# Macaron block on eight cores: expert blocks and weights laid out anew, C rows in flight, work moved to the add stage

**Profile.** How to read it: one execution, slowest core, us unless ns; L and a number is a source line. 1 busy time by engine, 2 the same in 40 slices (tenths; PEclk the granted TensorE clock), 3 DMA queues, 4 the chain that set the end, 5 groups by cost and what they waited for, 6 DMA issues and landing times. The chain is left out here.

```text
span 5132.2 us, 57175 instructions; the slowest of 8 cores (5038.6 to 5132.2 us)
## 1 busy us (share of the span) xinstructions
PE 3677.2 (72%) x20064; PEld 1788.5 (35%) x20064; DVE 2017.5 (39%) x2265; ACT 1396.7 (27%) x2300; POOL 919.0 (18%) x799
## 2 busy tenths in 40 slices
PE   4099889995256888898854199999992557676566
PEld 2044344442113555555532044444440223222222
DVE  4111111112438888988855111111113345555433
ACT  3011111110115343633313011111110013677610
POOL 0512222211224000400000522222213120000011
PEclk8599999997557999999976599999996568888877
DMA  8799999984312444444443799999976230000112
GB/s 257 163 186 192 187 185 179 193 173 147 89 68 76 134 138 138 131 137 140 137 160 126 163 189 191 191 192 193 194 151 198 110 79 16 5 5 6 40 59 70
DMA packets 222962, 691.45 MB, mean 135 GB/s; under 512 B 25937, under 2 KB 45617, under 8 KB 222172
## 3 DMA queue, kind: packets, MB, share of 16 engines
q0 software_dynamic: 94272, 323.58, 35.5%
q1 hardware_dynamic: 126108, 355.82, 20.9%
q10 hardware_dynamic: 2304, 8.39, 0.5%
HBM read 794.29 MB, written 148.03 MB: 184 GB/s over the span
## 5 line engine op out<-in xcount | busy, mean ns | idle before, releaser
L488 PE MATMUL me_pm<-me_xT,me_w 128*128 128x512 bf16 x3840 | 878.2, 391 | 150.9 <-ACT me_h L517 68.3
L502 PE MATMUL me_po<-me_w,me_h 128*128 128x512 bf16 x3840 | 860.9, 381 | 47.9 <-issue 29.1
L517 ACT ACTIVATE me_h<-me_pm,me_b 128x512 bf16<-128x512 f32 x480 | 324.5, 687 | 1515.5 <-PE me_pm L488 1370.3
L488 PEld LDWEIGHTS me_pm<-me_xT,me_w 128*128 128x128 bf16 x3840 | 381.9, 100 | 642.3 <-issue 220.4
L888 PE MATMUL mb_py<-mb_s,mb_dg 128*128 128x512 f32 x1024 | 507.2, 618 | 129.1 <-DVE mb_s L934 121.0
L529 DVE COPY me_xT<-me_ptr 128x1024 bf16<-128x1024 bf16 x120 | 82.4, 687 | 1198.3 <-PE me_ptr L474 1000.3
L502 PEld LDWEIGHTS me_po<-me_w,me_h 128*128 128x128 bf16 x3840 | 370.3, 98 | 491.4 <-issue 75.1
L912 PEld LDWEIGHTS mb_pu<-mb_mt,mb_zh 128*128 128x128 bf16 x6144 | 355.8, 99 | 249.2 <-issue 248.9
L912 PE MATMUL mb_pu<-mb_mt,mb_zh 128*128 128x128 bf16 x6144 | 390.8, 221 | 61.7 <-DVE mb_s L945 32.1
L934 DVE TENSOR_TENSOR mb_s<-mb_s,mb_cbc 128x1024 f32<-128x1024 f32 x256 | 378.2, 1477 | 134.8 <-DMA mb_cbc<-c_scr 113.4
L546 DVE TENSOR_TENSOR me_y<-me_po,me_b 128x512 f32<-128x512 f32 x240 | 164.6, 690 | 674.9 <-PE me_po L502 541.2
(11 more groups left out here) (193 smaller groups left out, 3010.5 us busy)
## 6 DMA issues: line engine op xcount, KB each, us to landing
mb_cbc<-c_scr SPq DMA_DIRECT2D x256, 512.0 KB, 3.9
yslots<-me_y SPq DMA_DIRECT2D x120, 512.0 KB
x_scr<-x_sb SPq DMA_DIRECT2D x64, 512.0 KB, 2.6
me_x<-xslots SPq DMA_DIRECT2D x30, 1024.0 KB
x_sb<-x_scr SPq DMA_DIRECT2D x48, 512.0 KB, 4.9
xslots<-mf_zero SPq DMA_DIRECT2D x1, 15360.0 KB, 54.4
x_sb<-x_in SPq DMA_DIRECT2D x1, 8192.0 KB, 29.4
y_scr<-mb_y SPq DMA_DIRECT2D x16, 512.0 KB, 5.4
```

The lines of the kernel that those rows point to most:

```text
L488: i = e.matmul(pm[nh % 3][:], w1[b % 2][:, fc * DHID + hc * 128:fc * DHID + hc * 128 + 128], xT[b % 2][:, sl(fc, BS)], start=(fc == 0), st ...
L502: i = e.matmul(po[no % 3][:], h[:, hc * BS + tk * 128:hc * BS + tk * 128 + 128], w2[b % 2][:, hc * D + half * 512:hc * D + half * 512 + 51 ...
L517: e.activation(out=h[:, sl(hc, BS)], in_=pm[nh % 3][:], func=AF.Relu, bias=b1[b % 2][:, hc:hc + 1]).then_inc(M.hf.up(), 1)
```

**Old kernel.**

| what | us or share |
|---|---|
| median of 3 runs (lowest to highest) | 5115.91 (5061.8 to 5138.3) |
| the profiled execution's time; its span | 5134.09; 5132.2 |
| spans of the eight cores | 5038.6 to 5132.2 |
| granted TensorE clock of a core | 0.839 to 0.862 |
| PE busy; DVE; ACT; POOL | 3677.2 (72%); 2017.5 (39%); 1396.7 (27%); 919.0 (18%) |
| matmuls with W1 (L488), with W2 (L502), both mixtures | 878.2; 860.9 |
| first to last expert matmul, both mixtures | 252.3 to 3875.7 |
| software-generated DMA queue: moved; share of 16 engines | 323.58 MB; 35.5% |
| hardware DMA queue q1: moved; share | 355.82 MB; 20.9% |
| median time of a C row's load (L866, 256 loads of 512 KB) | 3.9 |

**Computes.**

```python
# layer 0
x = x + 0.5 * ffn0(layernorm(x))      # mixture 1
x = x + attn0(layernorm(x))           # Mamba-like scan
x = x + 0.5 * ffn0(layernorm(x))      # mixture 2, the same weights as mixture 1
# layer 1
x = x + 0.5 * ffn1(layernorm(x)); x = x + attn1(layernorm(x)); x = x + 0.5 * ffn1(layernorm(x))

def ffn0(z):                           # E = 8 experts, two of them per token
    tk_g, tk_i = top_k(softmax(z @ gate_W), 2);  tk_g = tk_g / (sum(tk_g) + 1e-8)
    cw = sum(one_hot(tk_i, E) * tk_g[..., None], axis=1)
    out = z
    for e in range(E):                 # W1[e]: 1024 x 2048, W2[e]: 2048 x 1024
        out = out + cw[:, e:e + 1] * (relu(z @ W1[e] + b1[e]) @ W2[e] + b2[e])
    return out

def attn0(z):                          # 16 states per feature
    Bm, Cm = z @ W_B.T + b_B, z @ W_C.T + b_C
    Delta = softplus(z @ W_Delta.T + b_Delta + bias_Delta)
    A_bar = exp(A * Delta[..., None]);  B_bar = 1.0 / A * (A_bar - 1.0) * Bm[..., None, :]
    # over the tokens: state = state * A_bar + z[..., None] * B_bar; y = einsum('bdn,bn->bd', state, C)

def ffn1(z):
    return z @ (W + up_aux @ (lora_up @ (lora_down @ down_aux))).T + b
```

**Change tried.**

- Mixture 2 uses blocks of 256 rows: 23 of them. Mixture 1 keeps 15 blocks of 512.
- Block k below 8 belongs to expert k, and further blocks of an expert come after the eighth. The weights of the first eight blocks are loaded by plain DMAs, those of the others are gathered by row indices as before. W1 of expert 0 is loaded from the beginning of the mixture's front stage.
- W1 and W2 are rewritten as bf16 to memory by 64 DMAs during Mamba's main stage, and mixture 2 reads them from there.
- Three semaphores count the C rows in Mamba's main stage, so up to three loads are in flight.
- The B·C term (two f32 matmuls, a multiply and a subtraction per token tile) moves from Mamba's front to its add stage. x is stored once, whole, in the front. The preparation of layer 1's weight moves from behind mixture 2 into the same add stage, where x and y are loaded two tiles at a time.

The core of the diff:

```diff
-NB, BS = 15, 512
-NSLOT = NB * BS
-MF_SIGS = ("ld tab zero xr cast tfe lg lge lt own ex sel cnt xst idx fill gone")
+
+NSLOT = 15 * 512
+NOV = 15
...
+    r.bs, r.nb = bs, (2 * S - 8) // bs + 8
+    r.w1, r.w2 = w1, w2
...
+    r.first = m.sb("me_w1", [128, NC * DHID], BF16)
...
+def of_expert(wr, k):
+    return wr.rearrange("(cc q) h -> q cc h", q=NE * 128)[k * 128:(k + 1) * 128]
...
+            e.tensor_tensor(out=n8[3][:], in0=n8[2][:], in1=t_("e7"), op=ALU.add).then_inc(own.up(), 1)
+            e.tensor_tensor(out=em(w[6]), in0=em(w[2]), in1=ei(prk[:, 0:128]), op=ALU.add).then_inc(own.up(), 1)
+            done()
+            e.scalar_tensor_tensor(out=em(w[0]), in0=em(w[6]), scalar=float(BS), in1=over_i(n8[3]),
+                                   op0=ALU.is_ge, op1=ALU.mult).then_inc(own.up(), 1)
+            done()
+            e.tensor_tensor(out=em(w[0]), in0=em(w[0]), in1=over_i(t_("e0")), op=ALU.add).then_inc(own.up(), 1)
+            done()
+            e.scalar_tensor_tensor(out=w[6][:], in0=w[0][:], scalar=float(BS), in1=w[6][:],
+                                   op0=ALU.mult, op1=ALU.add).then_inc(own.up(), 1)
...
+            e.dma_start(r.first.rearrange("p (cc h) -> p cc h", h=DHID), of_expert(r.w1, 0)).then_inc(M.pre.up(16), 16)
...
+            e.wait_ge(M.pre.h, M.pre.at(16))
...
-    w1 = [m.sb("me_w1", [128, NC * DHID], BF16) for _ in range(2)]
+    BS, NB = r.bs, r.nb
+    NK = BS // 128
+    w1 = [r.first, m.sb("me_w1", [128, NC * DHID], BF16)]
...
+                if 1 <= b < 8:
+                    e.dma_start(w1[k].rearrange("p (cc h) -> p cc h", h=DHID), of_expert(r.w1, b)).then_inc(w1s[k].up(16), 16)
+                if b < 8:
+                    e.dma_start(b1[k][:], st.b1r[sl(b, 128), :]).then_inc(b1s[k].up(16), 16)
+                else:
+                    for j in range(8):
+                        e.indirect_dma_start(w1[k][:, sl(j, DHID)], None, r.w1, rows(j)).then_inc(w1s[k].up(16), 16)
+                    e.indirect_dma_start(b1[k][:], None, st.b1r, rows(0)).then_inc(b1s[k].up(16), 16)
                 if b >= 2:
-                    e.wait_ge(M.of.h, M.of.at(8 * (b - 1)))
-                    e.wait_ge(M.ye.h, M.ye.at(8 * (b - 1)))
-                for j in range(8):
-                    e.indirect_dma_start(w2[k][:, sl(j, DHID)], None, st.W2r, rows(j)).then_inc(w2s[k].up(16), 16)
-                e.indirect_dma_start(b2[k][:], None, st.ffn_b2,
-                                     bass.IndirectOffsetOnAxis(ap=r.eb[:, b:b + 1], axis=0)).then_inc(w2s[k].up(16), 16)
+                    e.wait_ge(M.of.h, M.of.at(2 * NK * (b - 1)))
+                    e.wait_ge(M.ye.h, M.ye.at(2 * NK * (b - 1)))
+                if b < 8:
+                    e.dma_start(w2[k].rearrange("p (cc h) -> p cc h", h=DHID), of_expert(r.w2, b)).then_inc(w2s[k].up(16), 16)
+                    e.dma_start(b2[k][:], bass.AP(tensor=st.ffn_b2.tensor, offset=b * D,
+                                                  ap=[[0, 128], [1, D]])).then_inc(w2s[k].up(16), 16)
+                else:
+                    for j in range(8):
+                        e.indirect_dma_start(w2[k][:, sl(j, DHID)], None, r.w2, rows(j)).then_inc(w2s[k].up(16), 16)
+                    e.indirect_dma_start(b2[k][:], None, st.ffn_b2,
+                                         bass.IndirectOffsetOnAxis(ap=r.eb[:, b - 8:b - 7], axis=0)
+                                         ).then_inc(w2s[k].up(16), 16)
...
-                e.wait_ge(M.xte.h, M.xte.at(4 * b + 4))
-                e.wait_ge(w1s[b % 2].h, w1s[b % 2].at(128 * (b // 2 + 1)))
+                e.wait_ge(M.xte.h, M.xte.at(NK * b + NK))
+                if b:
+                    e.wait_ge(w1s[b % 2].h, w1s[b % 2].at(w1n[b]))
...
@@ stage_mamba_front @@
-            for t in range(NT):
-                e.wait_ge(M.gm.h, M.gm.at(t + 1))
-                e.tensor_tensor(out=xs(t), in0=xs(t), in1=tmp[t % 2][:], op=ALU.subtract).then_inc(M.xsub.up(), 1)
 
         @block.sync
         def _(e):
             e.dma_start(bias[:], st.b_BCD).then_inc(M.ld.up(16), 16)
             e.dma_start(g.adl.rearrange("p (cc n) -> p cc n", n=16),
                         st.A.rearrange("(cc p) n -> p cc n", p=128)).then_inc(M.ld.up(16), 16)
-            e.dma_start(at_[:], st.AT).then_inc(M.ld.up(16), 16)
             e.dma_start(g.step[:], st.step).then_inc(M.ld.up(16), 16)
+            e.dma_start(st.x_scr.rearrange("(n p) d -> p n d", p=128),
+                        c.x.rearrange("p (n d) -> p n d", d=D)).then_inc(M.xst.up(16), 16)
...
-                for t in range(4 * G, 4 * G + 4):
-                    e.wait_ge(M.xsub.h, M.xsub.at(t + 1))
-                    e.dma_start(st.x_scr[sl(t, TT), :], xs(t)).then_inc(M.xst.up(16), 16)
+                e.wait_ge(M.cb.h, M.cb.at(G + 1))
+                if G:
+                    e.wait_ge(M.cbst.h, M.cbst.at(16 * G))
+                e.dma_start(st.cb_scr[:, sl(G, 512)], cb[G % 2][:]).then_inc(M.cbst.up(16), 16)
...
-            def gmul(t):
-                e.wait_ge(M.gt.h, M.gt.at(t + 1))
-                if t >= 2:
-                    e.wait_ge(M.xsub.h, M.xsub.at(t - 1))
-                e.tensor_tensor(out=tmp[t % 2][:], in0=g.zh[:, sl(t, D)], in1=pgt[:], op=ALU.mult).then_inc(M.gm.up(), 1)
...
@@ stage_mamba_main @@
-                if j:
-                    e.wait_ge(M.cld.h, M.cld.at(16 * j))
                 if j >= 3:
                     e.wait_ge(M.pc.h, M.pc.at(j - 2))
                 e.dma_start(cbc[j % 3][:], bass.AP(tensor=st.c_scr.tensor, offset=n * S + h * HT,
-                                                   ap=[[0, 128], [1, HT]])).then_inc(M.cld.up(16), 16)
+                                                   ap=[[0, 128], [1, HT]])).then_inc(cl[j % 3].up(16), 16)
...
-            for h in range(2):
-                for n in range(16):
-                    low_part(h, n)
+            def convert(i):
+
+                e.wait_ge(M.scan.h, M.scan.at(4 * i + 1))
+                src, dst = ((st.W1r, st.W1b), (st.W2r, st.W2b))[i % 2]
+                e.dma_start(dst[sl(i // 2, 256), :], src[sl(i // 2, 256), :]).then_inc(M.cv.up(16), 16)
+
+            for n in range(16):
+                low_part(0, n)
+            for i in range(28):
+                convert(i)
+            for n in range(16):
+                low_part(1, n)
+            for i in range(28, 64):
+                convert(i)
+            e.wait_ge(M.cv.h, M.cv.at(64 * 16))
...
@@ stage_mamba_add @@
-        @block.sync
-        def _(e):
-            for t in range(NT):
-                if t:
-                    e.wait_ge(M.xl.h, M.xl.at(16 * t))
-                e.dma_start(c.x[:, sl(t, D)], st.x_scr[sl(t, TT), :]).then_inc(M.xl.up(16), 16)
-
-        @block.scalar
-        def _(e):
-            for t in range(NT):
-                if t:
-                    e.wait_ge(M.yl.h, M.yl.at(16 * t))
-                e.dma_start(yb[t][:], st.y_scr[sl(t, TT), :]).then_inc(M.yl.up(16), 16)
-
-        @block.vector
-        def _(e):
-            for t in range(NT):
-                e.wait_ge(M.xl.h, M.xl.at(16 * (t + 1)))
-                e.wait_ge(M.yl.h, M.yl.at(16 * (t + 1)))
-                e.tensor_tensor(out=c.x[:, sl(t, D)], in0=c.x[:, sl(t, D)], in1=yb[t][:], op=ALU.add).then_inc(M.add.up(), 1)
-            e.wait_ge(M.add.h, M.add.at(NT))
...
@@ stage_mamba_add (new) @@
+        @block.sync
+        def _(e):
+            e.dma_start(at_[:], st.AT).then_inc(M.lda.up(16), 16)
+            e.dma_start(cb[:], st.cb_scr).then_inc(M.lda.up(16), 16)
+            for t in range(NT):
+                if t >= 2:
+                    e.wait_ge(xls[t % 2].h, xls[t % 2].at(16 * (t // 2)))
+                e.dma_start(c.x[:, sl(t, D)], st.x_scr[sl(t, TT), :]).then_inc(xls[t % 2].up(16), 16)
...
+        @block.scalar
+        def _(e):
+            for t in range(NT):
+                if t >= 2:
+                    e.wait_ge(yls[t % 2].h, yls[t % 2].at(16 * (t // 2)))
+                if t >= 4:
+                    e.wait_ge(M.add.h, M.add.at(2 * (t - 4) + 1))
+                e.dma_start(yb[t % 4][:], st.y_scr[sl(t, TT), :]).then_inc(yls[t % 2].up(16), 16)
+
+        @block.gpsimd
+        def _(e):
+            e.dma_start(ldT[:], st.lora_downT).then_inc(P.ld.up(16), 16)
+            e.dma_start(dax[:], st.down_aux).then_inc(P.ld.up(16), 16)
+            e.dma_start(luT[:], st.lora_upT).then_inc(P.ld.up(16), 16)
+            e.dma_start(upT[:], st.up_auxT).then_inc(P.ld.up(16), 16)
+            for q in range(4):
+                if q >= 2:
+                    e.wait_ge(P.wet.h, P.wet.at(4 * (q - 1)))
+                if q:
+                    e.wait_ge(P.cp.h, P.cp.at(16 * q))
+                e.dma_start(wt[q % 2].rearrange("p (ci o) -> p ci o", o=D),
+                            st.WT.rearrange("(ci p) o -> p ci o", p=128)[:, 2 * q:2 * q + 2, :]).then_inc(P.cp.up(16), 16)
...
+            def gterm(t):
+
+                if t >= 2:
```

(71 more changed lines are left out.)

135 lines of the change are left out of this document (61 added, 74 removed).

**Predicted.** The prediction took TensorE and the DMA engines as both close to full in the expert stages. Its savings, 135 + 44 + 75 + 35 + 40, about 330 us, gave 4785 us, between 4680 and 4920.

**Outcome.** Run time went up by 5.0%.

| | before | after |
|---|---|---|
| median, us (runs) | 5127.1 (4, from 5061.8 to 5212.1) | 5356.09 (4, from 5309.47 to 5456.37) |
| ratio, 95% interval | | 1.0495 [1.0291, 1.0698] |
| profiled execution's time; span, us | 5134.09; 5132.2 | 5375.35; 5373.8 |
| granted TensorE clock of the cores | 0.839 to 0.862 | 0.789 to 0.815 |
| software DMA queue | 323.58 MB, 35.5% | 466.87 MB, 40.4% |

What follows compares the result with a forecast made beforehand.

Steps and rivals of the forecast that it cites:

- The step that failed: Mamba's main stage: three C rows in flight remove most of a 109.7 us wait, conversion and TensorE return some: 75 less.
- 256-row bf16 blocks: Mixture 2: some 34 to 36 us per block, 23 blocks about 805 us instead of about 940, 135 less.
- the early W1: Start of each mixture: loading the first W1 early saves about 22 us in each, 44 in the sum.
- The pace by bytes read: Mixture 2's weight loads: bytes read at 326 GB/s set the pace, so a bf16 block of 8.4 MB takes 26 us.
- The smaller terms: Mamba front 50 us less, add stage 15 more, preparation about 40 less, early W1 about 22 less in each mixture.
- The Mamba front: Mamba's front: without the B·C term's matmuls, for which it waits 74 us, 50 us less.
- The preparation moved away: Behind mixture 2: the preparation, about 45 us with its loads, goes under the add stage, 40 less in the sum.
- The stretch with the add stage: Add stage: longer with the B·C term, it takes back 15 us of the Mamba front's 50.
- Mixture 1 gained: Start of mixture 1: the early load of the first W1 saves about 22 us.
- The other side: Mixture 2: written bytes and packets set the weights' pace, 55 us per block, 1270 us, kernel 5210; slower had chance 0.03.

**Why the prediction was wrong.**

**The main cause.** During Mamba's main stage the change rewrites W1 and W2 as bf16 to memory. Run in a stage of its own, this takes 596 us, with a DMA share of 1.00. The main stage without it takes 957 to 992 us, with it 1563: all of its time was added, none was hidden. VectorE waited 604.0 us for C rows, which landed in 17.5 us instead of 3.9. With the conversion left out, and mixture 2 put back to f32 weights and 512 rows, the kernel took 4821.25 us, 0.9505 [0.9408, 0.9601] of before, while the change took 1.0495.

**Why none of it was hidden.** The stage's own loads of C rows, repeated alone with nothing else on the core, take 836 us. 836 + 596 = 1432 us is more than the 957 us that the stage needs without the conversion, and the two streams together came to about that sum: 1563 us, of which the first 53 (1407 to 1460) had hardly any DMA (share 0.08). The stage itself shows the contest: while GpSimd issued no conversion for 93 us VectorE was busy for up to 44.68 of 50 us, and for 10.33 of 50 when five copies had gone out at once. That the two streams add up is thus measured; which resource they share, the DMA engines or the memory behind them, is not, and no run kept the conversion and left the C rows out.

**The step that failed.** The prediction said that three C rows in flight remove most of a 109.7 us wait, that "the conversion's DMAs and TensorE ... give some back", and booked 75 us less for the stage. It was 468 us more. The rise in rows in flight itself was priced rightly (1095 to 992 us with the conversion left out). The conversion's 596 us had no term in the sum: it is in it only as part of the 35 us between 109.7 and 75. A price was at hand from the rows: 67 MB to write at the 163 GB/s of the weights' queue is 412 us, nearly four times the stage's wait. Only the DMA share of 0.42 before makes it look as if there was room for it; the prediction doesn't say that it read the share so, and such a reading misleads. The C rows moved 127 GB/s at that share (135 with the stage's other traffic) and only 160 GB/s at a share of 1.00. Nor does the weights' rate hold for a copy from memory to memory, which wrote 113 GB/s (66.85 MB in 590 us).

**What was not the cause.** Three loads in flight don't hinder each other enough to matter: without the conversion DVE waits 1 to 34 us for them. With packets of one row instead of eight in the conversion the main stage still took 1597 us, and with 256 DMAs of a quarter of the size 1559 us. VectorE's own work is as long as before. TensorE's is longer, at a granted clock of 0.82 instead of 0.97 over the stage, but it is busy for only 1026 of 1563 us, and it waits for VectorE.

**Mixture 2.** The prediction gave its 256-row bf16 blocks 35 us each and 157 us of gain, with the early W1. The pace by bytes read was right for the eight blocks with plain loads (32.8 us). The other 15, whose weights are gathered by index, took 42.6 us, and the gain was 81 us. With plain loads for all 23 blocks (a kernel that gives the last 15 blocks other weights than theirs, for the time alone) the stage fell by another 110 us, at 34.0 us per block. The term that was left out is the gathers: 9 of them per matrix, one issued each 1.21 us, 22 us per block on GpSimd, whose start hangs on a buffer's release. That was harmless in a block of 63 us; in a block of 35 it wasn't. What in that chain binds was not taken apart. With f32 weights in 512-row blocks, without any conversion, the same stage took 963.8 us: what the 596 us of conversion served saved 46 us.

**The smaller terms** had the right sign. The Mamba front gained 95 us instead of 50. 65 of them lie in its 16 token tiles (1351.0 to 1490.0 us before, 1297.7 to 1372.1 after); that the store of x tile by tile left them too may be a part of it and was not tested. The preparation moved away gained 54 instead of 40. The stretch with the add stage lost 51 instead of 15: in the add stage TensorE is busy for 97.89 of 110 us with f32 matmuls at 1093 ns (granted clock 0.50), while DVE is busy for 76. Mixture 1 gained 43 instead of 22, a figure that one trace gives loosely: in seven kernels that don't differ there, the same stretch lasted 1149 to 1204 us.

**The other side.** The prediction's way to a slower kernel was that written bytes set the pace of bf16 weights. They don't: from 3300 to 3480 us the software queue wrote 47.26 MB of bf16 weights, 263 GB/s, where it had written 115.31 MB in 800 us before, 144 GB/s. The 5210 us that it gave are on the measured side, but for another reason; and by its own terms (1270 instead of 940 us for mixture 2, the other 194 us of gain kept) the sum is about 5250.

**What to carry to other kernels.**

The share of DMA time in use says little about the room left: the same main stage moved 151 GB/s at a share of 0.66 in one kernel and of 0.83 in another, and C rows alone, three in flight, 160 GB/s at 1.00. Ask what the stream that is there reaches when nothing holds it back, and take the room from that; when a row's landing time is nearly the pace of the loop (3.9 of 4.3 us here), the room is small whatever the share says. Work put under another stage is free only on an engine that is free there; price it alone first (596 us), and set it against what its result saves (46 us here).

Halving a block halves its compute but not the number of instructions that fetch its weights; count those per block.

**What the runs showed of the hardware.**

- 256 broadcast loads of 512 KB, each the same 4 KB of memory to 128 partitions, ran at 160 GB/s with three in flight and nothing beside them. Plain weight loads without a cast ran at 306 GB/s (with that stage's loads and stores of token rows) at a share of 0.98. Why a broadcast of one row is half as fast was not tested.
- The copy with a cast from memory to memory read 134 MB and wrote 67 MB in 596 us, 338 GB/s of memory traffic in all. The Trainium skill ("HBM Reference", Specifications) gives about 358 GB/s per core when both cores of a pair stream; the trace comes to 94% of it. It would explain, which no run here tests, why the copy writes at less than the 163 GB/s of the loads into SBUF, whose reads of 326 GB/s are near the same figure.
- The Trainium skill ("Perfetto Trace Analysis", Identifying the Most-Contended Engine) advises against occupancy as a measure for DMA and for memory utilization. The first half is borne out here (shares of 0.42 and 1.00 for 127 and 160 GB/s of C rows). The second would have misled as well: 160 GB/s looks low, and is all that this stream gave with three loads in flight.
